# Two attentions and two mixtures of experts: the first mixture's second product in fp32 from an unsplit input, key blocks built two groups at once, more zero products at the start, new orders

### What is the reference?

```python
x = x + attn_block(layernorm(x))        # windowed attention with rope, 16 heads of 8, then an FFN of 352
x = x + first_mixture(layernorm(x))     # the part that the change rewrites
x = x + attn_global(layernorm(x))       # windowed attention and a global one on every 128th key
x = x + second_mixture(layernorm(x))    # top 2 of 8 linear experts with bias

def first_mixture(flat):                # T = 512 tokens a core, H = 128, F = 256, E = 8, all fp32
    gate_probs = softmax(flat @ router_w)
    topk_w, topk_idx = top_k(gate_probs, 2)
    cw = zeros(T, E).at[arange(T)[:, None], topk_idx].add(topk_w / topk_w.sum(-1, keepdims=True))
    h = silu(einsum('td,edf->etf', flat, w1))
    y = einsum('etf,efd->etd', h, w2)   # the second product
    return einsum('etd,te->td', y, cw)
```

### What does the change do?

The second product of the first mixture takes the hidden values and the second weights as they are, in fp32: four matmuls for an expert and a half instead of twelve in fp16. The high and low halves, the split of the second weights and their semaphores go; the hidden values have four buffers instead of two, and the weights are no longer scaled, so a factor moves in `pick`. Where a half has two tiles, ScalarE builds the key blocks of groups 1 and 2 in four instructions of double size (`blocks_two`) instead of eight, or of four beside VectorE's. The zero products of the five `warm` steps on TensorE go from 7, 0, 1, 3, 3 to 14, 2, 3, 0, 4. All four orders are new; of TensorE's only the first changed lines are shown, and ScalarE's and VectorE's are left out.

```diff
+HS = 4
...
-    spread(0,0,0) spread(0,0,1) spread(0,0,2) spread(0,0,3) warm(3) v(0,0) spread(0,1,0) spread(0,1,1) spread(0,1,2)
-    max(0,0,0) max(0,0,1) spread(0,1,3) turn_half(0,2) max(0,0,2) max(0,0,3) project(0,2) max_rows(0,0) warm(4) exp(0,0,0)
-    exp(0,0,1) max(0,1,0) max(0,1,1) spread(0,2,0) spread(0,2,1) spread(0,2,2) exp(0,0,2) max(0,1,2) max(0,1,3)
...
+    spread(0,0,0) spread(0,0,1) spread(0,0,2) spread(0,0,3) max(0,0,0) v(0,0) spread(0,1,0) spread(0,1,1)
+    spread(0,1,2) spread(0,1,3) max(0,0,1) max(0,0,2) turn_half(0,2) max(0,0,3) project(0,2) max_rows(0,0) max(0,1,0)
+    max(0,1,1) warm(4) exp(0,0,0) exp(0,0,1) spread(0,2,0) spread(0,2,1) spread(0,2,2) exp(0,0,2) max(0,1,2) max(0,1,3)
...
 POOL_ORDER = """
-    begin clear_v rstd(0,0) rstd(0,1) rstd(0,2) key_mask split_gates(0) blocks_pool(0,0,3) base(0) blocks_pool(0,1,3)
-    split_m1(0) split_m1(1) blocks_pool(0,2,3) split_m2(0) rstd_tile(1,0) split_m2(1) split_m2(2) rstd_tile(1,1)
-    base(1) h_plus_x(0) h_plus_x(1) split_m1(2) split_m2(3) rstd(2,0) rstd_tile(1,2) split_gates(1) h_plus_x(2)
-    split_m1(3) rstd_tile(1,3) hidden_low(0,0) h_plus_x(3) hidden_low(0,1) gates(0) hidden_low(0,2) hidden_low(0,3)
-    hidden_low(0,4) rstd(2,1) hidden_low(0,5) hidden_low(0,6) hidden_low(0,7) hidden_low(1,0) hidden_low(1,1)
-    rstd(3,0) gates(1) hidden_low(1,2) hidden_low(1,3) x2(0) hidden_low(1,4) hidden_low(1,5) hidden_low(1,6)
-    hidden_low(1,7) blocks_pool(1,0,3) rstd(3,1) blocks_pool(1,1,3) bias_pair rstd_tile(4,0) split_we(0) split_we(1)
-    x2(1) rstd_tile(4,1) rstd_tile(4,2) rstd_tile(4,3) joined(0,4) joined(0,5) joined(0,6) joined(0,7) joined(1,4)
-    joined(1,5) joined(1,6) joined(1,7)
+    begin clear_v rstd(0,0) rstd(0,1) rstd(0,2) key_mask blocks_pool(0,0,3) blocks_pool(0,1,3) base(0)
+    blocks_pool(0,2,3) split_gates(0) split_gates(1) rstd_tile(1,0) split_m1(0) split_m1(1) rstd_tile(1,1) base(1)
+    h_plus_x(0) h_plus_x(1) split_m1(2) split_m1(3) rstd(2,0) rstd_tile(1,2) rstd_tile(1,3) gates(0) bias_pair
+    h_plus_x(2) h_plus_x(3) rstd(2,1) gates(1) rstd(3,0) blocks_pool(1,0,3) rstd(3,1) blocks_pool(1,1,3) x2(0) x2(1)
+    split_we(0) rstd_tile(4,0) split_we(1) rstd_tile(4,1) rstd_tile(4,2) joined(0,4) joined(0,5) joined(0,6)
+    joined(0,7) rstd_tile(4,3) joined(1,4) joined(1,5) joined(1,6) joined(1,7)
...
-        WARM = (7, 0, 1, 3, 3)
+        WARM = (14, 2, 3, 0, 4)
...
-        hs = sb("moe_hidden", [P, 2, 2, TH])
-        hp = sb("moe_hidden_pair", [P, 2, 2, 2, TH], F16)
-        m2p = sb("m2_pair", [P, 2, 2 * E, D], F16)
+        hs = sb("moe_hidden", [P, HS, 2, TH])
...
-                            pe.wait_ge(s_blocks_act, done("blocks_act", L, H, 1))
+                            pe.wait_ge(s_blocks_two, done("blocks_two", L, H))
                     elif f == 2:
                         pe.wait_ge(s_rows_act, done("rows_act", L, H, 2))
-                        pe.wait_ge(s_blocks_act, done("blocks_act", L, H, 2))
+                        if single(L, H):
+                            pe.wait_ge(s_blocks_act, done("blocks_act", L, H, 2))
...
             def moe_down(H, e):
                 u = E * H + e
-                if H == 0:
-                    pe.wait_ge(s_m2p, done("split_m2", e // 2))
                 if u == 0:
+                    pe.wait_ge(s_in["m2"], 16)
                     pe.wait_ge(s_x1, done("x1", 0))
                 if u >= 2:
                     pe.wait_ge(s_acc, u - 1)
-                pe.wait_ge(s_hhi, u + 1)
-                for n, (a, b) in enumerate(PRODUCTS):
-                    if n == 2:
-                        pe.wait_ge(s_hlo, u + 1)
-                    for j in range(2):
-                        for m in range(2):
-                            mm = pe.matmul(bank(u % 2)[:, P * j:P * (j + 1)], hp[:, u % 2, a, m, P * j:P * (j + 1)],
-                                           m2p[:, b, 2 * e + m], start=(n == 0 and j == 0 and m == 0), stop=(n == 2 and m == 1),
-                                           skip_group_check=True)
+                pe.wait_ge(s_hs, u + 1)
+                for j in range(2):
+                    for m in range(2):
+                        mm = pe.matmul(bank(u % 2)[:, P * j:P * (j + 1)], hs[:, u % HS, m, P * j:P * (j + 1)],
+                                       IN["m2"][:, 2 * e + m], start=(m == 0), stop=(m == 1))
                 mm.then_inc(s_y, 1)
...
+            def blocks_two(L, H):
+
+                act.wait_ge(s_rows_act, done("rows_act", L, H, 2))
+                act.wait_ge(s_rows_dve, done("rows_dve", L, H, 1))
+                for h in range(4):
+                    ins = act.activation(kd[0:PAIR, 1:3, blk(H, L), h, :],
+                                         kq[0:PAIR, 1:3, 0, tok(H, L)].rearrange("p g (b k) -> p g b k", k=KB),
+                                         ACT.Copy, scale=own_head[0:PAIR, h:h + 1])
+                ins.then_inc(s_blocks_two, 1)
...
-            def hidden_high(H, e):
-
-                u = E * H + e
-                act.wait_ge(s_hs, u + 1)
-                if u >= 2:
-                    act.wait_ge(s_y, u - 1)
-                copy(hp[:, u % 2, 0], hs[:, u % 2]).then_inc(s_hhi, 1)
...
-                half = 0.5 * (1.0 if k else 0.5 / WSCALE) / WSCALE
+                half = 0.5 * (1.0 if k else 0.5) / WSCALE
...
                 dve.wait_ge(s_mth, u + 1)
-                if u >= 2:
-                    dve.wait_ge(s_hlo, u - 1)
-                dve.scalar_tensor_tensor(hs[:, u % 2], mth[:, u % 2], 1.0, pair(2 + u % 2), ALU.add, ALU.mult).then_inc(s_hs, 1)
+                if u >= HS:
+                    dve.wait_ge(s_y, u - HS + 1)
+                dve.scalar_tensor_tensor(hs[:, u % HS], mth[:, u % 2], 1.0, pair(2 + u % 2), ALU.add, ALU.mult).then_inc(s_hs, 1)
...
-            def split_m2(c):
-                pool.wait_ge(s_in["m2"], 16)
-                at = slice(4 * c, 4 * (c + 1))
-                split(IN["m2"][:, at], m2p[:, 0, at], m2p[:, 1, at]).then_inc(s_m2p, 1)
-
-            def hidden_low(H, e):
-                u = E * H + e
-                pool.wait_ge(s_hhi, u + 1)
-                pool.tensor_tensor(hp[:, u % 2, 1], hs[:, u % 2], hp[:, u % 2, 0], ALU.subtract).then_inc(s_hlo, 1)
...
```

More of the change, by code:

```diff
@@ new lines @@
+    max(0,1,1) warm(4) exp(0,0,0) exp(0,0,1) spread(0,2,0) spread(0,2,1) spread(0,2,2) exp(0,0,2) max(0,1,2) max(0,1,3)
+    pv(0,0,0) max(0,1,4) pv(0,0,1) max(0,1,5) pv(0,0,2) v(0,1) max_rows(0,1) spread(0,2,3) max(0,2,0) max(0,2,1)
+    exp(0,1,0) exp(0,1,1) out(0,0) max(0,2,2) max(0,2,3) exp(0,1,2) exp(0,1,3) max(0,2,4) max(0,2,5) pv(0,1,0)
+    pv(0,1,1) exp(0,1,4) max(0,3,0) max_rows(0,2) max(0,3,1) pv(0,1,2) pv(0,1,3) pv(0,1,4) max(0,3,2) max(0,3,3)
+    turn_tile(1,0) exp(0,2,0) exp(0,2,1) out(0,1) exp(0,2,2) max(0,3,4) pv(0,2,0) pv(0,2,1) pv(0,2,2) max(0,3,5)
@@ L105 @@
[L105 to L109, removed]
@@ L110 @@
-    turn_tile(4,1) logits(0) exp(1,3,1) exp(1,3,2) out(1,2) logits(1) exp(1,3,3) exp(1,3,4) pv(1,3,0) expert(0,0)
-    turn_tile(4,2) pv(1,3,1) pv(1,3,2) pv(1,3,3) pv(1,3,4) expert(0,1) logits(2) out(1,3) expert(1,0) expert(1,1)
-    expert(2,0) turn_tile(4,3) expert(2,1) logits(3) expert(3,0) expert(3,1) expert(3,2) expert(3,3) collect
+    pv(0,3,3) turn_half(2,0) pv(0,3,4) turn_tile(1,2) moe_up(0,0) route_logits(0) moe_up(0,1) out(0,3) moe_up(0,2)
+    moe_down(0,0) moe_up(0,3) turn_tile(1,3) moe_down(0,1) ffn_up(1,0) ffn_up(1,1) ffn_up(1,2) moe_up(0,4)
@@ new lines @@
+    moe_down(0,2) moe_up(0,5) ffn_down(1) moe_down(0,3) moe_up(0,6) moe_up(0,7) moe_down(0,4) turn_half(2,1)
+    moe_down(0,5) moe_up(1,0) route_logits(1) moe_up(1,1) moe_down(0,6) moe_down(0,7) moe_up(1,2) moe_up(1,3)
+    moe_down(1,0) moe_down(1,1) moe_up(1,4) moe_up(1,5) moe_down(1,2) turn_half(3,0) moe_down(1,3) project(1,0)
+    moe_up(1,6) moe_down(1,4) moe_up(1,7) spread(1,0,0) spread(1,0,1) spread(1,0,2) moe_down(1,5) spread(1,0,3)
+    moe_down(1,6) moe_down(1,7) v(1,0) max(1,0,0) max(1,0,1) max(1,0,2) max(1,0,3) turn_half(3,1) max(1,1,0)
@@ new lines @@
+    project(1,1) max(1,1,1) max_rows(1,0) max(1,1,2) max(1,1,3) exp(1,0,0) exp(1,0,1) spread(1,1,0) spread(1,1,1)
+    spread(1,1,2) max(1,1,4) pv(1,0,0) max(1,1,5) exp(1,0,2) g_scores pv(1,0,1) max(1,2,0) spread(1,1,3) v(1,1)
+    max_rows(1,1) max(1,2,1) max(1,2,2) pv(1,0,2) exp(1,1,0) exp(1,1,1) g_turn max(1,2,3) exp(1,1,2) exp(1,1,3) g_out
+    max(1,2,4) max(1,2,5) pv(1,1,0) out(1,0) exp(1,1,4) max_rows(1,2) max(1,3,0) max(1,3,1) pv(1,1,1) pv(1,1,2)
+    max(1,3,2) pv(1,1,3) pv(1,1,4) max(1,3,3) exp(1,2,0) exp(1,2,1) turn_tile(4,0) max(1,3,4) max(1,3,5) pv(1,2,0)
@@ L113 @@
+    exp(1,2,2) exp(1,2,3) out(1,1) exp(1,2,4) pv(1,2,1) pv(1,2,2) max_rows(1,3) pv(1,2,3) pv(1,2,4) gate_bias
+    logits(0) turn_tile(4,1) expert(0,0) logits(1) exp(1,3,0) exp(1,3,1) expert(0,1) exp(1,3,2) exp(1,3,3) out(1,2)
+    exp(1,3,4) pv(1,3,0) pv(1,3,1) pv(1,3,2) pv(1,3,3) pv(1,3,4) turn_tile(4,2) expert(1,0) out(1,3) logits(2)
```

(69 more changed lines are left out.)

17 lines of the change are left out of this document (removed).

### What does the profiler show before the change?

How to read it: one execution, slowest core, us unless ns; L and a number is a source line. 1 busy time by engine, 2 the same in 40 slices (tenths; PEclk the granted TensorE clock), 3 DMA queues, 4 the chain that set the end, 5 groups by cost and what they waited for, 6 DMA issues and landing times.

```text
span 139.6 us, 5552 instructions; the slowest of 8 cores (134.9 to 139.6 us)
## 1 busy us (share of the span) xinstructions
PE 127.7 (91%) x2292; PEld 91.2 (65%) x2292; DVE 105.3 (75%) x305; ACT 88.2 (63%) x210; POOL 84.9 (61%) x144
## 2 busy tenths in 40 slices
PE   6899989989999997799999799689899999999992
PEld 2165546566877885688798597345775888864371
DVE  2243788998683867899899799974889784968892
ACT  0431797997655633786587778955897766543270
POOL 7200890999999989667678798910019997020730
PEclk9999999999999999999999999977999999999999
DMA  5699940000000000000000000000000000000001
GB/s 107 161 234 367 337 163 0 5 7 9 5 0 5 0 5 0 5 0 0 0 5 0 2 5 0 7 0 0 5 5 5 0 5 5 5 2 5 1 18 56
DMA packets 2772, 5.37 MB, mean 38 GB/s; under 512 B 430, under 2 KB 1966, under 8 KB 2488
## 3 DMA queue, kind: packets, MB, share of 16 engines
q1 hardware_dynamic: 2028, 4.56, 10.6%
q10 hardware_dynamic: 720, 0.46, 1.6%
...
## 4 chain that ended last, share of the span: by engine, by line
PE 45%; POOL 21%; DVE 15%; ACT 9%; issue 6%; DMA 1%; DVEq 0%; POOLq 0%
POOL moe_hidden_pair L1408 5%; PE banks L848 4%; PE banks L661 4%; PE banks L685 4%; POOL k_blocks L1384 4%; DVE moe_hidden L1259 4%; PE banks L688 4%; POOL m_pair L1393 4%; PE banks L506 3%; POOL rs L1362 3%; POOL in_m L1392 2%; DVE acc L1270 2%; POOL m_pair L1391 2%; ACT k_blocks L937 2%; PE banks L623 2%
## 5 line engine op out<-in xcount | busy, mean ns | idle before, releaser
L1140 DVE TENSOR_REDUCE maxima<-banks 128x3 f32<-128x480 f32 (+2 forms) x44 | 25.5, 609 | 6.1 <-PE banks L634 5.4
L967 ACT ACTIVATE probs<-banks 128x512 f32<-128x512 f32 (+1 forms) x36 | 19.7, 583 | 9.1 <-PE banks L666 6.0
L1408 POOL TENSOR_TENSOR moe_hidden_pair<-moe_hidden,moe_hidden_pair 128x512 f16<-128x512 f32 x16 | 18.5, 1168 | 4.3 <-ACT moe_hidden_pair L885 4.3
L1384 POOL TENSOR_SCALAR k_blocks<-k_q_rows,in_small 96x256 f16<-96x256 f16 (+1 forms) x20 | 9.0, 466 | 16.8 <-ACT k_q_rows L885 16.8
L623 PE MATMUL banks<-k_blocks,k_q_rows 96*32 96x480 f16 (+4 forms) x224 | 17.3, 312 | 2.0 <-ACT k_blocks L937 1.1
L885 ACT ACTIVATE k_q_rows<-banks 96x512 f16<-96x512 f32 (+2 forms) x23 | 11.7, 531 | 9.0 <-PE banks L567 4.4
L1361 POOL TENSOR_SCALAR ve<-mv 128x1 f32<-128x1 f32 (+1 forms) x17 | 3.3, 196 | 21.8 <-DVE mv L1057 10.8
L685 PE MATMUL banks<-probs,v_blocks 128*32 128x128 f32 (+3 forms) x448 | 16.1, 235 | 0.0
L688 PE MATMUL banks<-probs,in_small 128*32 128x128 f32 (+3 forms) x304 | 15.6, 265 | 0.0
L661 PE MATMUL banks<-k_q_rows,k_blocks 100*128 100x128 f16 (+3 forms) x224 | 13.6, 199 | 0.3 <-ACT k_q_rows L885 0.2
L661 PEld LDWEIGHTS banks<-k_q_rows,k_blocks 100*128 100x128 f16 x224 | 11.0, 98 | 3.8 <-issue 1.6
...
## 6 DMA issues: line engine op xcount, KB each, us to landing
...
```

What stands on the lines that cost most here:

```text
L967: act.activation(probs[:, n_fill % 3, 0:n], bank(2 + n_fill % 2)[:, 0:n], ACT.Exp, scale=SCALE).then_inc(s_exp, 1)
L1140: dve.tensor_reduce(mx[:, J, heads[0]:heads[0] + n], bank(n_fill % 2)[:, 0:wide * n].rearrange("p (a b) -> p a b", a=n), AX.X, ALU.max).th ...
L1408: pool.tensor_tensor(hp[:, u % 2, 1], hs[:, u % 2], hp[:, u % 2, 0], ALU.subtract).then_inc(s_hlo, 1)
```

### What were the times without the change?

| what | value |
|---|---|
| time, median of 3 runs | 140.54 us (140.42 to 141.62) |
| time of the profiled execution | 141.34 us |
| its span on the slowest core | 139.6 us |
| TensorE (PE) matmuls busy | 127.7 us, 91% |
| VectorE (DVE) busy | 105.3 us, 75% |
| ScalarE (ACT) busy | 88.2 us, 63% |
| GpSimd (POOL) busy | 84.9 us, 61% |
| high halves of the hidden values on ScalarE, 16 steps | 10.0 us |
| PE busy from 60 to 90 us | 28.0 of 30 us |
| PE busy from 90 to 100 us | 8.2 of 10 us |

### What happened to the run time?

Faster: a run takes 2.8% less time than it did.

The kernel after takes 136.88 us (136.51 to 137.09), the kernel before 140.62 us with one more run beside it: a ratio of 0.972 [0.968, 0.977], 3.7 to 3.9 us less. The profiled execution took 137.09 us, its span on the slowest core is 135.3 us (139.6 before), and the eight spans lie between 133.2 and 135.3 us (134.9 to 139.6 before).

A forecast was written before the change was run, and what follows sets the result against it. TensorE, busy for 127.7 of 139.6 us, was taken to bound the kernel. The sum was 140.5 + 0.4 (fp32 product) - 2.3 (free GpSimd) - 1.0 (start) - 1.2 (orders, key blocks) = 136.4 us, range 133.2 to 139.8.

The forecast's parts named there:

- The start: TensorE at kernel start: fourteen zero products bring full rate at about 5 us, delaying the first transpose 1.2 us; -1.0 us net.
- the 4 us: Start: 8.1 us of products from 5.1 us on shrink by up to 4 us; VectorE's chain lets about half through.
- The 2.3 us from a free GpSimd: Second attention, from 87.7 us: earlier key blocks take most TensorE idle time and part of the slow stretch away; -2.3 us.
- The slow stretch: Key projection at 93.1 us: 1.15 us for two instructions of 256 columns; an earlier block build should remove part.
- The fp32 product: First mixture's second product on TensorE: +1.4 us of work, half of about 2 us idle time back; net +0.4 us.
- Orders and key blocks: Shorter GpSimd queues, double-size key blocks and new orders between 25 and 60 us and in the tail: -1.2 us.
- the strongest way to a slower kernel: Full rate fails or comes late, start 3 us later; fp32 adds 1.4 us, no idle back: about 142.0 us; slower 0.08.

### Why was the prediction right, and which of its steps weren't?

The kernel went from 140.6 to 136.9 us where 136.4 was forecast, inside the range. The main cause is TensorE's rate at the start. With fourteen zero products ahead for seven, and five for one between the first rope table and the spreading, put alone into the kernel before, three of four runs took 138.05 to 138.93 us beside 140.07 to 141.57 for six of seven of the kernel before, a ratio of 0.985 [0.976, 0.995]; with seven for fourteen in the kernel after it rose from 0.972 to 0.987 [0.981, 0.994] of the time before. So 1.5% of the time, about 2.1 us of the 3.9, came from there, measured from both sides. The other 1.8 us came from the rest, which is the 0.987 just named: the new orders and the larger key blocks more than paid for an fp32 product that by itself made the kernel 1.0% slower. The shares are less sure than the cause: each ratio is good to about 1%, and by the medians the zero products are worth 1.4 us one way (138.82 for 140.23) and 2.7 the other (139.61 and 136.88, on different chips). With fourteen zero products alone in the kernel before, the two fastest of six runs took 137.1 us, a ratio of 0.970, as much as the whole change, and two others 139.6; in the trace of one of these, cores 6 and 7 had fallen back to half rate at the start and cores 0, 5 and 6 at 90 us.

- **The start was put at -1.0 us and was worth twice that.** The mechanism was right: at half rate (1.2 of 2.4 GHz) a rope table took 2.07 us and a zero product 0.43 us; behind fourteen zero products it took 1.12 us on all cores. That this delays the first transpose was right as well (4.7 to 5.7 us before, 5.6 to 7.1 after). Two things were mis-sized. The forecast let only half of the 4 us by which the products shrink through to what follows. On the five cores that rose late, the third projection came 14.7 to 15.5 us behind the first transpose; after, it comes 11.0 to 11.7 us behind it on all eight, and as much in the kernel before with the zero products alone (11.0 to 11.6): the whole 4 us came through. And the cores differ, where the prediction took the one core of the page for all of them. Before, three of eight cores had risen behind seven zero products and then fell back between 7.9 and 8.5 us, and five rose late; the third projection started anywhere from 16.9 to 20.9 us. The metric is the slowest core, so what counts isn't the mean gain but that no core is left behind: after, the eight start at 16.8 to 18.1 us. The Trainium skill, "TensorE: Matmul & The Clock Gate", section "Part 1: The HAM clock gate (the "warmup" mystery)", says that the monitor's window is free-running and doesn't restart with the kernel, so that the point of the rise varies, by 500 ns either way. The traces agree that it varies, and by far more: behind seven identical zero products from 1.18 us on it came at 4.5 to 5.1 us on three cores of one execution and at 15.5 to 17.3 us on five. They can't show why.

- **The 2.3 us from a free GpSimd didn't come in that way.** The step said that GpSimd's late key blocks, at the end of the chain of waits, caused the thin stretch behind the first mixture. With the fp32 product alone and the old orders, GpSimd idled 8.3 us ahead of those blocks, and still the next key projection ended 5.5 us behind the last product of the mixture, before 5.4: VectorE's weighted sums, moments and maxima take as long, and the rows that the blocks are made of come no sooner. After, it's 5.0 us, with VectorE's own key blocks placed ahead of two sums. The slow stretch was another matter than the idle time: a fall to half rate that strikes some cores. It struck core 1 before, and four of eight cores in the kernel before with the extra zero products, at 1.0 to 1.5 us each. Over four traces with the old orders it struck 11 of 32 cores, with the fp32 product alone 3 of 8; over four with the new orders 1 of 32. So the free engines alone don't prevent it, and with the new orders it is rare. In those 5 us behind the mixture PE idles 1.1 us after, 1.4 with the fp32 product alone and 1.7 before (core 0); that this is how the orders do it is argued, not shown.

- **The fp32 product cost more than the row said, and the idle time came back as forecast.** In a row an fp32 instruction took 0.11 us, as the forecast had it: sixteen of the new ones took 1.79 us. By the Trainium skill, "FP8 and Floating Point Precision", section "TensorE Precision Notes", true fp32 takes four passes; the trace agrees, with 0.22 us for a product of 128 columns in two instructions, as much as an fp16 zero product of 512 columns takes at the full rate. But between the stage's other products the 128 instructions were busy 16.1 us, 0.126 each, for the 14.3 forecast. Alone, the change made TensorE busy 2.4 us more from the first product of the mixture to its last second product, where +1.4 was forecast; its idle time there fell from 2.3 to 1.4 us, 0.9 for the 1.0 forecast. So the net was +1.5 us for +0.4 (38.2 to 39.7 us, with the key projection behind it), and the kernel took 142.9 us beside 141.4, a ratio of 1.010 [1.002, 1.019]. Together with the free GpSimd this was forecast at -1.9 us.

- **Orders and key blocks were put at -1.2 us and gave more.** From the third projection to the end, core 0 took 115.4 us before, 116.6 with the fp32 product alone and 114.1 after: the orders and the double-size steps are worth 2.5 us there. Of these, 1.2 lie just ahead of the first mixture, whose first product starts 10.7 us behind the FFN's first for 11.9, and 0.9 are idle time of TensorE within it (1.4 to 0.5 us). The double-size key blocks are 0.56 us, by a trace in which they were halved again, and 0.3 of it is lost in the stretch behind; their effect on the time (138.1 us, 0.975 of before, for 0.972) is within the intervals. No run has the new orders without the fp32 product, so what they would give by themselves stays open.

So the sum behind the start was forecast at -3.1 us and is 1.3 us in a core's trace and 1.8 by the times, and the start at -1.0 and is about -2.1: two misses of 1.1 to 1.3 us of opposite sign. That the total came within 0.5 us of the forecast is in good part luck. The 142.0 us given for the strongest way to a slower kernel isn't the sum of its terms either: 140.5 + 3.0 + 1.4 - 2.3 - 1.2 is 141.4, and 143.7 without the 2.3.
